# One-hots for the inverse of 32 experts' ranks: four tiles per VectorE instruction, unrolled, one product in four on VectorE

## The chip, the cores and the metric

The kernel runs on one core of a Trainium2 chip. The metric is the device time in microseconds (us) of one execution, given as the median of several runs. Times inside an execution come from a hardware profile of one of them. The engines of the core are TensorE (PE; its weight loads PEld), VectorE (DVE), ScalarE (ACT), GpSimd (POOL) and SyncE (SP), which issues most of the transfers.

## The reference, cut to what matters

A two-layer network on 16 images of 16 x 16 positions and 128 channels, so 8192 tokens of 128 numbers. Layer 0 is a grouped 3 x 3 convolution and a mixture of 32 experts, layer 1 a windowed attention and a mixture of 8 experts. The part around the change is the selection in the first mixture:

```python
k = 8192 // 32                                  # 256
Sm = softmax(xf @ W_router + b_router)          # 8192 x 32
G_ek, idx_ek = top_k(Sm.T, k)                   # each expert picks its 256 tokens
tokens = xf[idx_ek]                             # 32 x 256 x 128
act = silu(tokens @ W_up[group] + b_up)
Eout = act @ W_down[e] + b_down
y = zeros.at[idx_ek].add(G_ek * Eout)
```

So each expert needs the list of the 256 tokens for which it is chosen; the order inside a list doesn't matter.

## The kernel before, in words

The work runs in stages, each engine with its own instruction stream, tied by semaphores. The first layer's convolution and router come first (to about 80 us). Then the 256th largest gate of every expert is found by rounds of counting (to 131 us). Two running sums then give each chosen token its place from 0 to 255 in its expert's list (`n_above`), shifted so that a token that isn't chosen falls outside. TensorE turns the places into token-major order in `psum` banks 0 and 1, and VectorE splits them (L846, L848) into a high part `hi16` (place / 16, chosen or not) and a low part `lo16` (place mod 16), both f16, 32 tiles of 128 tokens by 32 experts.

Now the inverse is needed: for each expert and place, the token. It is computed by one-hots and matmuls, tile by tile (u = 0 to 31):

- VectorE, L856: `oh_hi`, 256 elements per partition (2 halves of the experts, 8 high values, 16 experts): is the high part of this token's place this one? L859: `oh_lo`, 512 elements (16 low values, 32 experts): the same for the low part.
- ScalarE, L1296: `oh_id` = `oh_hi` times the token's number, a scalar per partition from `cst`.
- TensorE, L1569: two matmuls of 128 x 256, one for each half of the experts, `oh_id` against `oh_lo`, adding up over the 32 tiles in `psum` banks 4 and 5.

These three streams run over a ring of four buffers for each one-hot. The semaphores: `b_ohhi` and `b_oh` count hi and lo one-hots, `b_ohid` ScalarE's products, `b_ohmm` the tiles that TensorE has finished, begun at 4 so that the first four tiles wait for nothing. VectorE and ScalarE run this part as a loop on the engine (`Fori`, 8 rounds of 4 tiles), in which the tile is addressed by a register; TensorE's part is written out.

After the last tile VectorE picks the matching experts (`picked` L863, `ids_f` L868, `ids_x` L871), TensorE sums them (L1575), VectorE writes `idx` (L875) and its rewritten form `idx_w` (L878 to L886). GpSimd waits for `idx` and starts 12 gathers of 128 rows (`fetch`, L524); further gathers alternate with the additions of the experts' rows to `y_even` and `y_odd` (L534). TensorE, ScalarE and VectorE work on the gathered rows in eight groups of four experts (transposes L1451, up products L1594, Silu L1306, down products L1604). Attention and the second mixture follow. ScalarE loads the table for Silu right behind its last scaled one-hot (L1299).

Other lines that are read for their durations: L1126 (a one-hot of the last sort, f16, 128 x 2048 or 128 x 1024) with its successor L1129; L1134 and L1176 (VectorE products with a scalar per partition); L1445 (ScalarE product with a scalar per partition). The tensor `scratch` is a large area that is shared by stages: it holds the counts before this part and the gathered rows after it.

Of the kernel before, what the change touches and what calls it, by code (L numbers as in the profile page):

```python
# [13 lines left out]
F16 = mybir.dt.float16  # L14
I32 = mybir.dt.int32
BF16 = mybir.dt.bfloat16
ALU = mybir.AluOpType
ACT = mybir.ActivationFunctionType
AX = mybir.AxisListType

P = 128
IMAGES, SIDE = 16, 16
TOKENS = IMAGES * SIDE * SIDE
TILES = TOKENS // P
BLOCKS = TILES // 4
# [5 lines left out]
EXPERTS_B, GROUPS_B = 32, 8  # L31
# [6 lines left out]
SCALE = HDIM ** -0.5  # L38
CHUNKS_C = [(0, 4), (4, 8), (8, 20), (20, 32)]
SUM_TILES = 2  # L40
EXPERTS_D, FF_D = 8, 384
GATE_ROWS = 32
CHUNKS_D = FF_D // P
# [113 lines left out]
def metaformer(nc, const_at, x, conv_w, conv_b, w_router, router_bias, w_up, up_bias, w_down,  # L157
               qkv_w, qk_bias, v_bias, rel_bias, mask, gate_w, w1, w3, w2, const, out):
    with ExitStack() as ctx:
        def sb(name, shape, dt=F32):  # L160
            return ctx.enter_context(nc.sbuf_tensor(name, shape, dt))
# [7 lines left out]
        psum = ctx.enter_context(nc.psum_tensor("psum", [P, 8, 512], F32))  # L169
# [12 lines left out]
        scratch = sb("scratch", [P, 2 * BLOCKS * PAD * PAD])  # L182
        xpad = scratch[:, :].rearrange("p (n a b) -> p n a b", n=IMAGES, a=PAD)
        cst = sb("cst", [P, const.shape[1]])
# [11 lines left out]
        def shared(pool_of, offset, shape, dt=F32):  # L196

            n = 1
            for d in shape[1:]:
                n *= d  # L200
            words = n // 2 if dt in (F16, BF16) else n
            v = pool_of[:, offset:offset + words]
            if dt != F32:
                v = v.bitcast(dt)
            if len(shape) > 2:
                names = "abcdefg"[:len(shape) - 1]
                v = v.rearrange(f"p ({' '.join(names)}) -> p {' '.join(names)}",
                                **{c: d for c, d in zip(names, shape[1:])})
            return v, offset + words
# [25 lines left out]
        k_x, at = shared(arena_b, 0, [P, 2, 4, 2 * WIN])  # L235
        q_t, at = shared(arena_b, at, [P, 2, P])
        v_x = sb("v_x", [P, 2, 2, 8, 2, HDIM + 1])
        score, at = shared(arena, 0, [P, 2, HEADS * WIN])
        prob, at = shared(arena, at, [P, 2, HEADS * WIN])
        prob_t, at = shared(arena, at, [P, 2, HEADS * WIN])  # L240
# [38 lines left out]
        oh_lane, at = shared(scratch, 0, [P, RUNS_D, P, COLS_D], F16)  # L279
# [15 lines left out]
        rows_d, at = shared(arena, 0, [P, ROWS_D, P])  # L295
        silu_d, at = shared(arena, at, [P, 3, FF_D])
        act_d, at = shared(arena, at, [P, 3, FF_D])
        yx_d, at = shared(arena, at, [P, OUT_D, 2, P])
        w2_t, at = shared(arena, at, [P, 4, CHUNKS_D, P])
# [14 lines left out]
        gate_bits, at = shared(scratch, 0, [P, 2, SEG], I32)  # L314
        digit, at = shared(scratch, at, [P, 2, SEG])
        low_key, at = shared(arena_b, 0, [P, SEG])
        rank_keys = (digit[:, 0], low_key)
        is_above, at = shared(arena_b, at, [P, 2, SEG], F16)
        signs16, at = shared(arena_b, at, [P, SEG + HALF], F16)
# [16 lines left out]
        hi16, at = shared(arena_b, 2 * SEG, [P, TILES, EXPERTS_B], F16)  # L336
        lo16, at = shared(arena_b, at, [P, TILES, EXPERTS_B], F16)
        slot_hi = sb("slot_hi", [P, 2, 8, 16], F16)
        slot_lo = sb("slot_lo", [P, 16, EXPERTS_B], F16)
        oh_hi = sb("oh_hi", [P, 4, 2, 8, 16], F16)  # L340
        oh_id = sb("oh_id", [P, 4, 2, 8, 16], F16)
        oh_lo = sb("oh_lo", [P, 4, 16, EXPERTS_B], F16)
        picked = sb("picked", [P, 2, 16, 16])
        ids_f = sb("ids_f", [P, 2, 16])
        ids_x = sb("ids_x", [P, 2, 8, 16])
# [3 lines left out]
        wu_sb, at = shared(arena, 0, [P, 2, FF_B])  # L349
        wd_sb, at = shared(arena, at, [P, 2, 4, 3, P])  # L350
        bu_sb = sb("bu_sb", [P, GROUPS_B, 3])
        act_b, _ = shared(arena_b, 0, [P, 2, 3, 512])
        y_b, at = shared(arena, at, [P, 2, 4, P])
# [31 lines left out]
        b_oh, b_ohmm, b_ids, b_idt, b_idx, b_int, b_key, b_digit, b_cand, b_sign, b_won, b_higher, b_nsum = (  # L385
            sem(f"b_{s}") for s in ("oh", "ohmm", "ids", "idt", "idx", "int", "key", "digit", "cand", "sign", "won",
                                    "higher", "nsum"))
# [7 lines left out]
        b_ohhi, b_ohid = sem("b_ohhi"), sem("b_ohid")  # L395
# [231 lines left out]
        def _(dve):  # L627
# [221 lines left out]
                                               ALU.add).then_inc(dve_seq, 1)  # L849
                dve_n.next()  # L850
            dve.wait_ge(dve_seq, dve_n.now())
            with dve.Fori(0, TILES // 4) as i:
                for k in range(4):
                    u, b = 4 * i + k, k
                    dve.wait_ge(b_ohmm, u + 1)
                    nc.vector.tensor_tensor(oh_hi[:, b], hi16[:, bass.ds(u, 1), :].rearrange("p o (h e) -> p (o h) e", h=2)  # L856
                                            .unsqueeze(2).to_broadcast([P, 2, 8, 16]),
                                            slot_hi[:], ALU.is_equal).then_inc(b_ohhi, 1)
                    nc.vector.tensor_tensor(oh_lo[:, b], lo16[:, bass.ds(u, 1), :].to_broadcast([P, 16, EXPERTS_B]),  # L859
                                            slot_lo[:], ALU.is_equal).then_inc(b_oh, 1)  # L860
            dve.wait_ge(b_ohmm, 4 + TILES)
            for h in range(2):
                nc.vector.tensor_tensor(picked[:, h], psum[:, 4 + h, 0:256].rearrange("p (l e) -> p l e", e=16),  # L863
                                        C("same_e16").unsqueeze(1).to_broadcast([P, 16, 16]),
# [33 lines left out]
            for g in range(GROUPS_B):  # L898
                if g + 1 < GROUPS_B:
                    group_rows(g + 1)  # L900
                b = g % 2
# [271 lines left out]
            for m, n in enumerate(ON_PE_F):  # L1173
                for j in range(4):
                    for k in range(2):
                        ins = nc.vector.tensor_scalar(diag_f[:, m, j, k, :], ident, weights_i[:, k, 4 * n + j:4 * n + j + 1],  # L1176
                                                      None, ALU.mult)
# [3 lines left out]
            for n in ENDS_F:  # L1181
                tiles = slice(4 * n, 4 * n + 4)
# [8 lines left out]
                for t in range(4 * n, 4 * n + 4):  # L1191
                    ins = nc.vector.scalar_tensor_tensor(x_tok[:, t, :], back1[:, t, :], weights_i[:, 0, t:t + 1],
                                                         x_tok[:, t, :], ALU.mult, ALU.add)
# [6 lines left out]
        def _(act):  # L1200
# [87 lines left out]
                    rank_round(1, k)  # L1288

            token0 = const_at["token_id"][0]  # L1290
            with act.Fori(0, TILES // 4) as i:
                for k in range(4):
                    u, b = 4 * i + k, k
                    act.wait_ge(b_ohhi, u + 1)
                    act.wait_ge(b_ohmm, u + 1)
                    nc.scalar.activation(oh_id[:, b].rearrange("p h a e -> p (h a e)"),  # L1296
                                         oh_hi[:, b].rearrange("p h a e -> p (h a e)"), ACT.Copy,
                                         scale=cst[:, bass.ds(token0 + u, 1)]).then_inc(b_ohid, 1)
            nc.scalar.activation(total[:, 0:1], inv[:, 0:1], ACT.Silu)  # L1299
            act.wait_ge(b_one, 1)  # L1300
            for g in range(GROUPS_B):
# [138 lines left out]
            for n in ENDS_F:  # L1440
# [3 lines left out]
                for t in range(4 * n, 4 * n + 4):  # L1444
                    ins = nc.scalar.activation(back2[:, t, :], back2[:, t, :], ACT.Copy, scale=weights_i[:, 1, t:t + 1])  # L1445
# [3 lines left out]
        def _(pe):  # L1449
# [110 lines left out]
            for g in range(8):  # L1560
                ins = transpose(psum[:, g // 4, P * (g % 4):P * (g % 4 + 1)], n_above[:, P * g:P * (g + 1)])
                if g % 4 == 3:
                    ins.then_inc(b_ptr, 1)
            pe.sem_inc(b_ohmm, 4)
            for u in range(TILES):
                pe.wait_ge(b_oh, u + 1)
                pe.wait_ge(b_ohid, u + 1)
                for h in range(2):
                    ins = nc.tensor.matmul(psum[:, 4 + h, 0:256], oh_id[:, u % 4, h].rearrange("p a e -> p (a e)"),  # L1569
                                           oh_lo[:, u % 4, :, 16 * h:16 * h + 16], start=u == 0, stop=u == TILES - 1)  # L1570
                ins.then_inc(b_ohmm, 1)

            pe.wait_ge(b_ids, 1)
# [304 lines left out]
```

## Time and profile before

| | |
|---|---|
| time, median of 3 runs | 691.21 us (690.84 to 692.69) |
| profiled execution: span from first to last instruction | 688.9 us (the page gives no other time of it) |
| PE, DVE, ACT, POOL busy | 70%, 55%, 54%, 51% of the span |
| mean granted TensorE clock | 0.829 of full speed |
| the part with the one-hots | about 146 to 164.5 us |

The shares of busy time are averages over stages that have different limits; none of them says what sets the end. That is read from the chain of waits, which is followed back from the last instruction, and inside a stage from the timeline. In the rows further down, a line such as `L856` is a line of the kernel, the tile names say what is written and read, and a bracket tells how long the engine was idle just before and what ended it. Durations of instructions that follow each other on VectorE or ScalarE overlap by some hundredths of a microsecond, so the distance from start to start is less than the duration.

### The profile page before, as it was taken

To read this page: it belongs to the slowest core of one execution; us is meant where nothing else is said; L and a number is where in the kernel's file an instruction comes from. 1 tells how busy PE (TensorE), PEld (TensorE's weight loads), DVE (VectorE), ACT (ScalarE), POOL (GpSimd) and SP (SyncE) were. 2 spreads that over 40 slices of the span, in tenths; PEclk is the share of its full clock that TensorE was granted. 3 is DMA by queue.
4 is the path that set the end of the run, shared out by engine and by line. 5 is a ranking of instruction groups with operands and counts; after the bars stand their busy time and mean duration, and the time that the engine had idled before them with its cause. 6 is when DMAs were issued, how large, how long until landed. Compare 5 with 4: busy or idle time off the path is not lost.

```text
span 688.9 us, 13865 instructions
## 1 busy us (share of the span) xinstructions
PE 480.5 (70%) x4937; PEld 372.9 (54%) x4937; DVE 380.1 (55%) x1045; ACT 372.9 (54%) x789; POOL 352.4 (51%) x352
## 2 busy tenths in 40 slices
PE   4998411154755572269999998925998888888854
PEld 1345400121543451146787876404998888787754
DVE  4586688997111112389999999886222121222146
ACT  2488466345212111138878776212787777777733
POOL 3000000001788878266888887002777777777750
PEclk9999555558788777558999999765899999999996
DMA  7012469000446543700000000545111111111229
GB/s 278 2 39 58 107 189 368 27 0 9 108 104 154 104 98 27 251 2 1 3 3 3 2 4 2 135 90 163 47 50 51 50 51 50 51 47 51 50 67 339
DMA packets 40770, 55.77 MB, mean 81 GB/s; under 512 B 10464, under 2 KB 31008, under 8 KB 40320
## 3 DMA queue, kind: packets, MB, share of 16 engines
q1 hardware_dynamic: 29584, 40.64, 18.6%
q0 software_dynamic: 10688, 14.04, 9.6%
q8 instruction: 40, 0.66, 0.4%
q10 hardware_dynamic: 432, 0.23, 0.1%
q14 instruction: 26, 0.21, 0.1%
HBM read 34.99 MB, written 19.89 MB: 80 GB/s over the span
## 4 chain that ended last, share of the span: by engine, by line
POOL 28%; PE 25%; issue 16%; DVE 13%; ACT 9%; DMA 9%; SPq 0%; POOLq 0%; DVEq 0%; ACTq 0%
POOL arena L580 6%; POOL results L610 6%; DMA arena<-normed,gather_i 5%; POOL arena L602 4%; PE psum L1479 4%; PE psum L1451 4%; POOL scratch L524 3%; PE psum L1781 3%; ACT arena_b L1277 2%; PE psum L1765 2%; PE psum L1771 2%; POOL v_x L570 2%; POOL x_tok L563 2%; POOL y_odd L534 2%; ACT arena_b L1275 2%
## 5 line engine op out<-in xcount | busy, mean ns | idle before, releaser
L524 POOL DMA_INDIRECT scratch<-table,idx x32 | 33.7, 1054 | 172.0 <-DVE idx L875 162.5
L1164 DVE TENSOR_TENSOR arena<-arena,psum 128x384 f32<-128x384 f32 x71 | 39.3, 554 | 146.6 <-PE psum L1771 146.6
L602 POOL DMA_INDIRECT arena<-normed,gather_i x71 | 73.7, 1037 | 62.2 <-DVE gather_i L1140 40.8
L610 POOL DMA_INDIRECT results<-arena,dest_i x71 | 72.7, 1024 | 23.8 <-issue 14.7
L1451 PE MATMUL psum<-cst,arena 128*128 128x128 f32 x327 | 57.0, 287 | 28.8 <-DMA arena<-normed,gather_i 25.9
L580 POOL TENSOR_TENSOR arena<-arena,peak 128x1024 f32<-128x1024 f32 x32 | 60.9, 1904 | 25.4 <-DVE peak L987 25.4
L1396 ACT COPY arena_b<-w_sb 128x768 f32 x71 | 58.6, 825 | 22.8 <-issue 21.7
L1765 PE MATMUL psum<-arena,arena_b 128*128 128x128 f32 x426 | 60.5, 279 | 0.0
L1451 PEld LDWEIGHTS psum<-cst,arena 128*128 128x128 f32 x327 | 39.7, 144 | 38.1 <-DMA arena<-normed,gather_i 30.8
L1771 PE MATMUL psum<-arena,arena_b 128*128 128x128 f32 x426 | 60.1, 278 | 0.0
L1781 PE MATMUL psum<-arena 128*128 128x128 f32 x426 | 59.2, 276 | 0.0
L1306 ACT ACTIVATE arena_b<-psum,bu_sb 128x512 f32<-128x512 f32 (+1 forms) x24 | 16.5, 686 | 78.7 <-PE psum L1594 78.7
L1765 PEld LDWEIGHTS psum<-arena,arena_b 128*128 128x128 f32 x426 | 54.6, 196 | 0.0
L1771 PEld LDWEIGHTS psum<-arena,arena_b 128*128 128x128 f32 x426 | 54.3, 195 | 0.0
L1781 PEld LDWEIGHTS psum<-arena 128*128 128x128 f32 x426 | 52.8, 191 | 0.0
L1410 ACT ACTIVATE arena<-psum 128x384 f32<-128x384 f32 x71 | 34.9, 491 | 20.2 <-PE psum L1765 20.2
L1451 PE MATMUL psum<-cst,xn 128*128 128x128 f32 x72 | 18.4, 325 | 34.8 <-ACT xn L1319 24.5
L1675 PEld LDWEIGHTS psum<-v_x,arena 128*64 128x64 f32 x1024 | 33.9, 142 | 12.0 <-issue 12.0
L987 DVE TENSOR_REDUCE peak<-arena 128x16 f32<-128x1024 f32 x32 | 39.0, 1220 | 1.1
L1451 PE MATMUL psum<-cst,scratch 128*128 128x128 f32 x40 | 9.9, 401 | 42.2 <-DMA scratch<-table,idx 34.9
L980 DVE TENSOR_TENSOR arena<-psum,rel 128x1024 f32<-128x1024 f32 x32 | 38.8, 1213 | 0.8 <-ACT arena L1341 0.8
L1418 ACT COPY arena<-psum 128x256 f32<-128x256 f32 (+1 forms) x71 | 25.9, 364 | 23.6 <-PE psum L1781 23.5
(263 smaller groups left out, 1140.1 us busy)
## 6 DMA issues: line engine op xcount, KB each, us to landing
arena<-in_w_down_dram SPq DMA_DIRECT2D x8, 768.0 KB, 4.6
w_sb<-in_w_dram SPq DMA_DIRECT2D x3, 1536.0 KB, 11.4
table<-extra SPq DMA_DIRECT2D x8, 256.0 KB, 2.3
y_even<-x_tok SPq DMA_DIRECT2D x16, 128.0 KB
y_odd<-zeros SPq DMA_DIRECT2D x4, 512.0 KB
normed<-extra SPq DMA_DIRECT2D x8, 256.0 KB, 2.3
x_image<-x_tok SPq DMA_DIRECT2D x16, 128.0 KB
x_tok<-x_image SPq DMA_DIRECT2D x1, 2048.0 KB, 8.4
```

The source lines that it names most:

```text
L524: nc.gpsimd.indirect_dma_start(out=rows_b[:, e // 4 % 4, e % 4, :], out_offset=None, in_=table[:, :], in_offset=bass.IndirectOffsetOnAxis( ...
L580: nc.gpsimd.tensor_tensor(v, v, peak[:, t % 2, :].unsqueeze(2).to_broadcast([P, HEADS, WIN]), ALU.subtract).then_inc(c_sub, 1)
L602: nc.gpsimd.indirect_dma_start(out=rows_d[:, t % ROWS_D, :], out_offset=None, in_=normed[:, :], in_offset=bass.IndirectOffsetOnAxis(ap=gat ...
L610: nc.gpsimd.indirect_dma_start(out=results[:, :], out_offset=bass.IndirectOffsetOnAxis(ap=dest_i[:, t:t + 1], axis=0), in_=yx_d[:, t % OUT ...
L980: nc.vector.tensor_tensor(score[:, b, :].rearrange("p (q n) -> p q n", q=4), psum[:, 2:6, 0:4 * WIN], rel[:, b, :].rearrange("p (q n) -> p ...
L987: nc.vector.tensor_reduce(peak[:, b, :], heads(score[:, b, :]), AX.X, ALU.max).then_inc(c_mx, 1)
L1164: nc.vector.tensor_tensor(act_d[:, b, :], silu_d[:, b, :], psum[:, 4 + b, 0:FF_D], ALU.mult).then_inc(e_act, 1)
L1396: nc.scalar.copy(w13_t[:, t % 3], w13_sb[:, bass.ds(e, 1), :, :] .rearrange("p e k h -> p (e k) h")).then_inc(e_w, 1)
L1451: return nc.tensor.transpose(dst, src, ident)
L1765: ins = nc.tensor.matmul(psum[:, 1 + b, c:c + P], w13_t[:, b, 0, c:c + P], x_t, start=True, stop=True)
L1771: ins = nc.tensor.matmul(psum[:, 4 + b, c:c + P], w13_t[:, b, 1, c:c + P], x_t, start=True, stop=True)
L1781: ins = nc.tensor.matmul(psum[:, 7 * (t % 2), 0:P], act_d[:, t % 3, P * k:P * (k + 1)], w2_t[:, t % 4, k, :], start=k == 0, stop=k == CHUN ...
```

## The change

VectorE makes the hi one-hots of four tiles in one instruction (128 x 1024), and the lo one-hots in another (128 x 2048). Two buffers of four tiles take the place of four buffers of one tile; they lie in `scratch` now. The scaled one-hots of three of the four tiles stay on ScalarE (`IDS_ACT = 3`), that of the fourth goes to VectorE, as a `tensor_scalar` behind the lo one-hots. The loops on the engines are written out, and the scalars are addressed directly. VectorE and, with it, ScalarE wait for TensorE to be done with the block two before.

```diff
--- before.py
+++ after.py
@@ -38,6 +38,7 @@
 SCALE = HDIM ** -0.5
 CHUNKS_C = [(0, 4), (4, 8), (8, 20), (20, 32)]
 SUM_TILES = 2
+IDS_ACT = 3
 EXPERTS_D, FF_D = 8, 384
 GATE_ROWS = 32
 CHUNKS_D = FF_D // P
@@ -337,9 +338,9 @@
         lo16, at = shared(arena_b, at, [P, TILES, EXPERTS_B], F16)
         slot_hi = sb("slot_hi", [P, 2, 8, 16], F16)
         slot_lo = sb("slot_lo", [P, 16, EXPERTS_B], F16)
-        oh_hi = sb("oh_hi", [P, 4, 2, 8, 16], F16)
-        oh_id = sb("oh_id", [P, 4, 2, 8, 16], F16)
-        oh_lo = sb("oh_lo", [P, 4, 16, EXPERTS_B], F16)
+        oh_hi, at = shared(scratch, 0, [P, 2, 4, 2, 8, 16], F16)
+        oh_id, at = shared(scratch, at, [P, 2, 4, 2, 8, 16], F16)
+        oh_lo, at = shared(scratch, at, [P, 2, 4, 16, EXPERTS_B], F16)
         picked = sb("picked", [P, 2, 16, 16])
         ids_f = sb("ids_f", [P, 2, 16])
         ids_x = sb("ids_x", [P, 2, 8, 16])
@@ -849,16 +850,28 @@
                                                ALU.add).then_inc(dve_seq, 1)
                 dve_n.next()
             dve.wait_ge(dve_seq, dve_n.now())
-            with dve.Fori(0, TILES // 4) as i:
-                for k in range(4):
-                    u, b = 4 * i + k, k
-                    dve.wait_ge(b_ohmm, u + 1)
-                    nc.vector.tensor_tensor(oh_hi[:, b], hi16[:, bass.ds(u, 1), :].rearrange("p o (h e) -> p (o h) e", h=2)
-                                            .unsqueeze(2).to_broadcast([P, 2, 8, 16]),
-                                            slot_hi[:], ALU.is_equal).then_inc(b_ohhi, 1)
-                    nc.vector.tensor_tensor(oh_lo[:, b], lo16[:, bass.ds(u, 1), :].to_broadcast([P, 16, EXPERTS_B]),
-                                            slot_lo[:], ALU.is_equal).then_inc(b_oh, 1)
-            dve.wait_ge(b_ohmm, 4 + TILES)
+            token0 = const_at["token_id"][0]
+
+            def onehots(n):
+                b, tiles = n % 2, slice(4 * n, 4 * n + 4)
+                if n > 1:
+                    dve.wait_ge(b_ohmm, 4 * (n - 1))
+                nc.vector.tensor_tensor(oh_hi[:, b].rearrange("p k h a e -> p (k h) a e"),
+                                        hi16[:, tiles, :].rearrange("p k (h e) -> p (k h) e", h=2).unsqueeze(2)
+                                        .to_broadcast([P, 8, 8, 16]),
+                                        slot_hi[:, 0:1].to_broadcast([P, 8, 8, 16]), ALU.is_equal).then_inc(b_ohhi, 1)
+                nc.vector.tensor_tensor(oh_lo[:, b], lo16[:, tiles, :].unsqueeze(2).to_broadcast([P, 4, 16, EXPERTS_B]),
+                                        slot_lo[:].unsqueeze(1).to_broadcast([P, 4, 16, EXPERTS_B]),
+                                        ALU.is_equal).then_inc(b_oh, 1)
+                at = token0 + 4 * n + IDS_ACT
+                dve.wait_ge(b_ohhi, n + 1)
+                nc.vector.tensor_scalar(oh_id[:, b, IDS_ACT].rearrange("p h a e -> p (h a e)"),
+                                        oh_hi[:, b, IDS_ACT].rearrange("p h a e -> p (h a e)"), cst[:, at:at + 1], None,
+                                        ALU.mult).then_inc(b_oh, 1)
+
+            for n in range(BLOCKS):
+                onehots(n)
+            dve.wait_ge(b_ohmm, TILES)
             for h in range(2):
                 nc.vector.tensor_tensor(picked[:, h], psum[:, 4 + h, 0:256].rearrange("p (l e) -> p l e", e=16),
                                         C("same_e16").unsqueeze(1).to_broadcast([P, 16, 16]),
@@ -1288,14 +1301,16 @@
                     rank_round(1, k)
 
             token0 = const_at["token_id"][0]
-            with act.Fori(0, TILES // 4) as i:
-                for k in range(4):
-                    u, b = 4 * i + k, k
-                    act.wait_ge(b_ohhi, u + 1)
-                    act.wait_ge(b_ohmm, u + 1)
-                    nc.scalar.activation(oh_id[:, b].rearrange("p h a e -> p (h a e)"),
-                                         oh_hi[:, b].rearrange("p h a e -> p (h a e)"), ACT.Copy,
-                                         scale=cst[:, bass.ds(token0 + u, 1)]).then_inc(b_ohid, 1)
+            for n in range(BLOCKS):
+                b = n % 2
+                act.wait_ge(b_ohhi, n + 1)
+                if n > 1:
+                    act.wait_ge(b_ohmm, 4 * (n - 1))
+                for k in range(IDS_ACT):
+                    at = token0 + 4 * n + k
+                    nc.scalar.activation(oh_id[:, b, k].rearrange("p h a e -> p (h a e)"),
+                                         oh_hi[:, b, k].rearrange("p h a e -> p (h a e)"), ACT.Copy,
+                                         scale=cst[:, at:at + 1]).then_inc(b_ohid, 1)
             nc.scalar.activation(total[:, 0:1], inv[:, 0:1], ACT.Silu)
             act.wait_ge(b_one, 1)
             for g in range(GROUPS_B):
@@ -1561,13 +1576,14 @@
                 ins = transpose(psum[:, g // 4, P * (g % 4):P * (g % 4 + 1)], n_above[:, P * g:P * (g + 1)])
                 if g % 4 == 3:
                     ins.then_inc(b_ptr, 1)
-            pe.sem_inc(b_ohmm, 4)
             for u in range(TILES):
-                pe.wait_ge(b_oh, u + 1)
-                pe.wait_ge(b_ohid, u + 1)
+                n, k = divmod(u, 4)
+                pe.wait_ge(b_oh, 2 * n + (1 if k < IDS_ACT else 2))
+                if k < IDS_ACT:
+                    pe.wait_ge(b_ohid, IDS_ACT * n + k + 1)
                 for h in range(2):
-                    ins = nc.tensor.matmul(psum[:, 4 + h, 0:256], oh_id[:, u % 4, h].rearrange("p a e -> p (a e)"),
-                                           oh_lo[:, u % 4, :, 16 * h:16 * h + 16], start=u == 0, stop=u == TILES - 1)
+                    ins = nc.tensor.matmul(psum[:, 4 + h, 0:256], oh_id[:, n % 2, k, h].rearrange("p a e -> p (a e)"),
+                                           oh_lo[:, n % 2, k, :, 16 * h:16 * h + 16], start=u == 0, stop=u == TILES - 1)
                 ins.then_inc(b_ohmm, 1)
 
             pe.wait_ge(b_ids, 1)
```

## Rows read from the trace of the kernel before

**Rows 1.** Chain of waits in order of time, 140 to 172 (start us, us, what).
```profile
143.77 0.69 DVE arena_b L848
...
145.09 0.70 DVE arena_b L848
...
163.97 0.14 issue
...
168.55 1.20 POOL scratch L524
```

**Rows 2.** Table of waits, 164 to 300 (total us, times, longest).
```profile
POOL scratch L524 <- DVE idx L875: 162.5, 1, 162.5
```

**Rows 3.** Timeline of VectorE, 142 to 149 (start us, us, engine line op [idle before]).
```profile
143.05 0.69 DVE L846 TENSOR_SCALAR arena_b<-psum 128x512 f16<-128x512 f32 x1 [0.67 <-PE psum L1451]
...
146.15 0.29 DVE L856 TENSOR_TENSOR oh_hi<-arena_b,slot_hi 128x256 f16<-128x256 f16 x1 [0.37 <-DVE arena_b L848]
...
146.90 0.29 DVE L856 TENSOR_TENSOR oh_hi<-arena_b,slot_hi 128x256 f16<-128x256 f16 x1
...
147.45 0.28 DVE L856 TENSOR_TENSOR oh_hi<-arena_b,slot_hi 128x256 f16<-128x256 f16 x1
147.65 0.42 DVE L859 TENSOR_TENSOR oh_lo<-arena_b,slot_lo 128x512 f16<-128x512 f16 x1
147.99 0.28 DVE L856 TENSOR_TENSOR oh_hi<-arena_b,slot_hi 128x256 f16<-128x256 f16 x1
```

**Rows 4.** Timeline of all engines, 136 to 155: ScalarE's scaled one-hots.
```profile
146.58 0.51 ACT L1296 ACTIVATE oh_id<-oh_hi,cst 128x256 f16<-128x256 f16 x1 [16.91 <-DVE oh_hi L856]
...
147.33 8.03 ACT L1296 ACTIVATE oh_id<-oh_hi,cst 128x256 f16<-128x256 f16 x15 [0.24 <-DVE oh_hi L856]
```

**Rows 5.** Timeline of all engines, 162 to 165.3; last, line L1569 by itself (min/median/max).
```profile
163.04 0.28 DVE L856 TENSOR_TENSOR oh_hi<-arena_b,slot_hi 128x256 f16<-128x256 f16 x1
...
164.10 0.38 PE L1569 MATMUL psum<-oh_lo,oh_id 128*128 128x256 f16 x2 [0.16 <-ACT oh_id L1296]
...
L1569 PE MATMUL psum<-oh_lo,oh_id x64: 269/270/421, 147.2 to 164.2; 128*128 128x256 f16 x64
```

**Rows 6.** Groups by line, 144 to 168 (busy us, mean ns | idle before, releaser).
```profile
L1296 ACT ACTIVATE oh_id<-oh_hi,cst 128x256 f16<-128x256 f16 x32 | 16.2, 508 | 18.0 <-DVE oh_hi L856 17.2
...
L863 DVE TENSOR_TENSOR picked<-psum,cst 128x256 f32<-128x256 f32 x2 | 0.8, 418 | 0.9 <-PE psum L1569 0.9
```

**Rows 7.** Timeline of VectorE, 460 to 474.5: the one-hots of the last sort.
```profile
462.39 1.22 DVE L1126 TENSOR_TENSOR scratch<-conv_t,slot_lane 128x2048 f16<-128x2048 f16 x1
463.52 0.75 DVE L1129 TENSOR_TENSOR arena<-scratch,token_h 128x1152 f16<-128x1152 f16 x1
...
469.88 0.68 DVE L1126 TENSOR_TENSOR scratch<-conv_t,slot_lane 128x1024 f16<-128x1024 f16 x1
470.48 0.45 DVE L1129 TENSOR_TENSOR arena<-scratch,token_h 128x576 f16<-128x576 f16 x1
```

**Rows 8.** Products with a scalar per partition on VectorE: timelines 460 to 474.5, 664 to 673.9.
```profile
472.57 0.24 DVE L1134 TENSOR_SCALAR tile_digit<-cst,tile_e 128x9 bf16<-128x9 f32 x1
...
663.75 4.40 DVE L1176 TENSOR_SCALAR w_sb<-cst,weights_i 128x128 f32<-128x128 f32 x21
```

**Rows 9.** ScalarE with a scalar per partition: timeline 672 to 674, and line L1445.
```profile
672.45 1.28 ACT L1445 ACTIVATE scratch<-scratch,weights_i 128x128 f32<-128x128 f32 x4 [7.53 <-DMA scratch<-results]
...
L1445 ACT ACTIVATE scratch<-scratch,weights_i x20: 385/386/403, 672.4 to 684.3; 128x128 f32<-128x128 f32 x20
```

**Rows 10.** Stretches (busy us (x) of PE, PEld, DVE, ACT, POOL, granted clock, DMA).
```profile
147.20:153.00 5.80, 5.60 (x22) 1.50 (x22) 5.80 (x22) 5.38 (x11) 0.00 (x0) 0.50 0.00 1
153.00:164.50 11.50, 8.24 (x44) 2.70 (x42) 10.65 (x40) 10.89 (x22) 0.00 (x0) 1.00 0.00 0
...
175.00:178.00 3.00, 1.83 (x5) 1.22 (x6) 0.69 (x1) 0.00 (x0) 2.11 (x3) 0.50 0.23 55
```

**Rows 11.** Timeline of all engines, 160 to 182: the first group.
```profile
179.46 0.69 ACT L1306 ACTIVATE arena_b<-psum,bu_sb 128x512 f32<-128x512 f32 x1 [13.99 <-PE psum L1594]
```

## The prediction

> **What bounds the kernel now.** I read the chain of waits around the change first. From the last conversion to f16 of the ranks (L848, ends 145.79) it goes through VectorE's one-hots and TensorE's products to ScalarE's scaled one-hot of the last tile, 0.14 of issue, TensorE's products with it, then `picked`, `ids_x`, `idx` and GpSimd's first gather at 168.55 [rows 1]. The table of waits shows that GpSimd had stood 162.5 us for `idx` [rows 2]: its other four conditions were met long before, and nothing that a transfer or a weight load does in this stretch sets the end. Whatever time `idx` comes earlier, the first gather comes earlier, and all behind it waits for that. So the stage from 145.79 to TensorE's last product, which ends at 164.10 + 0.38 = 164.48 [rows 5] (18.7 us, 2.7% of the span), is on the path one for one, and it alone changes.
>
> Inside it the timeline of VectorE shows what sets the pace. The hi one-hot (L856) starts at 147.45, the lo (L859) at 147.65, the next hi at 147.99: 0.20 and 0.34, without idle time [rows 3]. From 147.45 (third tile) to 163.04 (last) there are 29 steps, 0.5375 each [rows 3, 5]. ScalarE's product lasts 0.508 and looks just as full, but it follows VectorE: x15 take 8.03, and (8.03 - 0.508) / 14 = 0.537 is VectorE's step [rows 4, 6]. TensorE is not the limit: at the end two matmuls of a tile span 0.38, 0.107 from start to start, and it waits 0.16 for ScalarE in each tile [rows 5]. VectorE is the bound, ScalarE close behind it.
>
> **The part that goes.** Of the old stage I count from the first hi, 146.15, to TensorE's end at 164.48: 18.33. Ahead of it VectorE idles 0.37 between L848 and the loop, where L848 follows the L846 that it waits for by 0.03 [rows 1, 3]: entering the loop costs 0.34. The first step takes 0.75 instead of 0.54 [rows 3]; that is in the 18.33.
>
> **VectorE's new block of four tiles.** Three instructions.
> - Hi: 128x1024 f16, TENSOR_TENSOR is_equal with a repeated operand. L1126 does just that kind in the last sort: the 1024 form starts at 469.88 and its successor at 470.48, so 0.60 from start to start.
> - Lo: 128x2048 f16. The same line from 462.39 to 463.52: 1.13 [rows 7]. Against today's 4 x 0.5375 = 2.15 these two need 1.73; the 0.42 are the fixed parts of six instructions. The new operands keep an innermost run of 16 or 32 neighbours, as the old ones do.
> - The scaled one-hot of the fourth tile: TENSOR_SCALAR 128x256 f16 with a scalar per partition. No row has it. Nearest from below: 128x9 bf16, 0.238 [rows 8], which leaves 0.16 from start to start if 0.08 overlap as between hi (0.29 long) and lo. From above: the same 0.238 plus 247 elements at the rate of f32 products (L863: 256 elements in 0.418 against hi's 0.28 for as many at twice the rate, so about 0.27 for 256, 1.06 ns each [rows 3, 6]) less 0.08: 0.42. The diagonals (L1176, 128x128 f32, scalar per partition) take 4.40 for 21, 0.206 apart [rows 8]. I take 0.21, the kind and scalar being the same.
> The block is T = 0.60 + 1.13 + 0.21 = 1.94, bounds 1.89 to 2.15. Its waits are free: hi's completion is signalled while lo runs, before the product needs it.
>
> The Trainium skill (VectorE: DVE Perf Modes, "The perf-mode tier table") gives tensor_scalar on 16-bit SBUF data four elements a cycle. With the 151 fixed cycles of its section on the errata that is an estimate of 0.22 us for the product, 0.14 apart, so T = 1.87 and a gain 0.5 us larger than the sum below; no run here shows that form yet.
>
> **ScalarE** makes three products per block. Its own spacing shows in L1445, same function with a scalar per partition, 128 elements: 0.386 long, four in 1.28, so 0.298 apart, 0.09 less than its duration [rows 9]. For 0.508 that is 0.42; the old 0.537 is the upper bound. Three need 1.3 to 1.6, under T: hidden, except in the last block.
>
> **TensorE** has 8 matmuls per block: 0.86 at 0.107, 1.70 at half clock (0.213, twice that; the longest of them, 0.42, is last [rows 5]), below T. Two buffers suffice: it ends a block at most 3.87 after the block's hi began (below), and hi two blocks on comes at 3.88, so not even the half clock makes VectorE wait notably.
>
> **The tail grows**, and this the sum must pay. Today the last tile's hi starts at 163.04 and TensorE ends 1.44 later [rows 5]. In the new last block, counted from its hi: hi lands at 0.68; ScalarE starts 0.15 later (hi lands 146.44, product 146.58 [rows 3, 4]) and its third product lands at 0.83 + 2 x 0.42 + 0.51 = 2.18. Lo lands at 0.60 + 1.22 = 1.82, VectorE's product at 2.02. TensorE starts at 1.96, does eight matmuls 0.107 apart (the third tile's are due at 2.39, after 2.18 + 0.14) and ends at 1.96 + 0.75 + 0.27 = 2.98. With ScalarE at 0.537 apart it is 3.14; at half clock 1.96 + 7 x 0.213 + 0.42 = 3.87 (the 0.14 from ScalarE or VectorE to TensorE as in the chain).
>
> **The sum.** New stage: 7 x 1.94 + 2.98 = 16.56, against 18.33: 1.77. The loop's entry: 0.34. Together 2.1 us. In the trace TensorE would end at 145.82 + 16.56 = 162.38. ScalarE's table load for Silu (1.28) moves with the end of its products; its first use is at 179.46 [rows 11], so it stays hidden. The one-hots lie in the scratch that held the counts, dead by then. The profiled span, 688.9, becomes 686.8. The page gives no other time for this execution; 2.3 us lie between its span and the median of the runs, 691.21, and I keep them: 691.21 - 2.1 = **689.1 us**. That is 0.3% faster, which is about what can be told here from no change (2.07 us): a border case.
>
> **What goes into the range.** The product's bounds move T by -0.05 to +0.21, the gain by +0.35 to -1.5. ScalarE's spacing: -0.16. If the 0.34 is not the loop's: -0.34. Half clock to the end: -0.9. All bad together leave no gain.
>
> **Rivals.**
> 1. *TensorE stays at half clock.* The table of stretches shows granted 0.50 (1.2 GHz) until 153, 1.00 (2.4 GHz) from there, after 5.8 us of matmuls [rows 10]. Before the rise it did two matmuls of 0.213 in every 0.54, and the level then held with two of 0.107. The new products come in bursts of eight: 1.70 of every 1.94 at half clock, 0.86 at full clock and then a pause of one us. For: the pauses, longer than any in the stage now. Against: the work in each 1.94 is no less than now. Price: 0.89 in the tail and 0.4 as VectorE then waits a little for buffers; gain 0.8, 690.4 us. The Trainium skill (TensorE: Matmul & The Clock Gate, "The HAM clock gate") has the throttled clock as the default that activity releases, and in "HAM oscillation" warns of bursts with waits of 3 to 5 us between them; the pauses here would be about 1, so by that rule too this is the lesser chance.
> 2. *The one-hot loses its double rate (slower than before).* Wider instructions with a repeated outer dimension could run at one element per 1.04 ns. An element costs 0.53 ns more: hi 0.60 + 0.54 = 1.14, lo 1.13 + 1.07 = 2.20, T = 3.55. The tail becomes 1.14 + 2.28 + 0.14 + 1.02 = 4.58; stage 7 x 3.55 + 4.58 = 29.4, 11.1 longer, less 0.34: 702.0 us. It decides once the block takes over 1.94 + 0.30 = 2.24. Against: L1126 holds the rate at 2048 elements with a repeated operand [rows 7].
> 3. *VectorE's product is dear.* A scalar per partition, a wait in front, 0.42 or somewhat more: gain 0.6, 690.6 us. For: no row of the form. Against: L1176 at 0.206.
> 4. *The cheap case.* Product 0.16 or less, straight code without a bubble at either engine: gain 2.6, 688.6 us.
> 5. *It is given back behind the stage.* The clock was again 0.50 from 175 to 178, where the first group's products begin [rows 10]; coming 2 us earlier, they may meet the rise that follows later relative to themselves, which would cost 1 to 2 us: about 690.7 us. Nothing says that this goes one way more than the other.
>
> **How the numbers follow.** Forecast (gain 1.5 to 2.6): 0.61. Rival 1: 0.11. Rival 2: 0.04. Rival 3: 0.07. Rival 4: 0.09. Rival 5: 0.08. The range: forecast and rivals 1, 3, 4 and 5, with the 0.4 us by which the lowest run lies under the median: 687.9 to 690.9. Faster by over 0.3% is half of the forecast's, a little more, plus rival 4 and some of rival 5's other side: 0.47. Slower by over 0.3%: rival 2 and a little scatter, 0.05. The rest, 0.48, is within 0.3%.
>
> **What would show it.** In the changed profile: hi 0.68, lo 1.22, product about 0.29 long; block starts 1.94 apart; the first hi within 0.05 of L848's end; VectorE without idle time until the last block; ScalarE waiting for hi in each block, TensorE for lo; `picked` 2.1 us earlier, likewise the first gather, and everything from there to the end at the same distance. I am wrong if block starts are over 2.1 apart, if the granted clock is 0.50 at the last products, or if the gather comes 2 us earlier and the end does not.

## The result, and the profile after

The changed kernel took 689.9 us (median of 21 runs), the kernel before 692.69 (21 runs beside them; the three runs shown first had 691.21). The ratio is 0.9959, 95% interval [0.9943, 0.9976]: 2.8 us faster, between 1.7 and 3.9. The forecast was 2.1 us and 689.1 us. Two repetitions gave 0.996 [0.9932, 0.9987] and 0.9966 [0.9941, 0.9991]. The run that was first profiled took 764 us, because in it TensorE's granted clock stayed at 0.50 through attention (320 to 460 us), far behind the change, and two of 29 runs of the kernel before were as long (766 and 769 us). So the rows below are of a repetition of the changed kernel (span 685.9), whose one-hots have the same times.

The chain of waits of the changed kernel around the change (start us, us, what):

```profile
145.20 0.70 DVE arena_b L849
145.90 0.02 issue
145.92 0.69 DVE scratch L859
146.62 1.14 DVE scratch L863
147.75 0.20 DVE scratch L868
147.95 0.60 DVE scratch L859
...
159.55 0.60 DVE scratch L859
160.15 1.15 DVE scratch L863
161.30 0.05 issue
161.34 1.06 PE psum L1585 x8
162.40 0.02 issue
162.43 0.77 DVE picked L876 x2
...
166.58 1.20 POOL scratch L525
```

It answers to [rows 1]. The chain no longer passes through ScalarE at all: it is hi (L859), lo (L863), product (L868) on VectorE, eight times, then the last eight matmuls. What was L848 is L849 now, 0.02 ahead of the first hi instead of 0.37. To compare kernels I take one stretch that starts with the last L849 (L848 before) and ends where `picked` starts, and call it the stage: 145.09 to 164.52 was 19.43 us, 145.20 to 162.43 is 17.23. The gather starts 21.38 after L849, against 168.55 - 145.09 = 23.46. Between `picked` and the gather lie four matmuls in f32 (L1591, L1575 before) that fall outside the stage: they take 0.63 us at full clock and 1.05 at half, 0.92 in the profile of before, so the gather's start also moves by up to 0.4 with the clock, whatever the one-hots do.

The groups by line of the same kernel, 144 to 168 (busy us, mean ns | idle before, releaser), answer to [rows 6]:

```profile
L1585 PE MATMUL psum<-scratch 128*128 128x256 f16 x64 | 10.8, 326 | 7.6 <-DVE scratch L863 7.4
L1311 ACT ACTIVATE scratch<-scratch,cst 128x256 f16<-128x256 f16 x24 | 10.4, 497 | 21.3 <-DVE scratch L859 21.3
L863 DVE TENSOR_TENSOR scratch<-arena_b,slot_lo 128x2048 f16<-128x2048 f16 x8 | 9.8, 1221 | 0.0
...
L859 DVE TENSOR_TENSOR scratch<-arena_b,slot_hi 128x1024 f16<-128x1024 f16 x8 | 5.5, 685 | 0.0
L868 DVE TENSOR_SCALAR scratch<-scratch,cst 128x256 f16<-128x256 f16 x8 | 2.2, 280 | 0.0
```

VectorE is never idle (0.0 in all three), and both others wait for it. The three durations 0.685, 1.221 and 0.280 are the forecast's 0.68, 1.22 and 0.29.

### The profile page after: what moved, and what is told of

The parts are those of the page before. It is cut to its first block, busy times and chain, and to the rows that moved or that the text cites. A ratio compares the mean times of both kernels' runs of the same rounds, so it can differ in the third digit from the quotient of the medians.

```text
span 762.3 us, 13588 instructions
## 1 busy us (share of the span) xinstructions
PE 552.5 (72%) x4937; PEld 433.1 (57%) x4937; DVE 379.2 (50%) x1005; ACT 368.8 (48%) x781; POOL 350.6 (46%) x352
## 4 chain that ended last, share of the span: by engine, by line
POOL 26%; issue 22%; PE 20%; DVE 14%; DMA 10%; ACT 7%; SPq 1%; POOLq 0%; DVEq 0%; ACTq 0%
POOL arena L581 7%; DMA arena<-normed,gather_i 5%; POOL results L611 5%; PE psum L1494 4%; PE psum L1466 3%; POOL arena L603 3%; PE psum L1797 3%; POOL scratch L525 3%; PE psum L1781 2%; ACT arena_b L1290 2%; POOL v_x L571 2%; PE psum L1787 2%; POOL x_tok L588 2%; ACT arena_b L1288 2%; POOL x_tok L564 1%
## 5 line engine op out<-in xcount | busy, mean ns | idle before, releaser
L1466 PE MATMUL psum<-cst,arena 128*128 128x128 f32 x327 | 80.4, 384 | 29.0 <-DMA arena<-normed,gather_i 27.2
L611 POOL DMA_INDIRECT results<-arena,dest_i x71 | 72.6, 1023 | 23.6 <-issue 14.1
L1466 PEld LDWEIGHTS psum<-cst,arena 128*128 128x128 f32 x327 | 61.1, 201 | 37.7 <-DMA arena<-normed,gather_i 30.6
L1691 PEld LDWEIGHTS psum<-v_x,arena 128*64 128x64 f32 x1024 | 52.7, 208 | 22.3 <-ACT arena L1364 20.9
L1347 ACT ACTIVATE arena_b<-psum,qb_scaled 128x128 f32<-128x128 f32 x32 | 11.7, 367 | 105.3 <-PE psum L1646 105.3
L1691 PE MATMUL psum<-v_x,arena 128*64 128x18 f32 x1024 | 56.1, 262 | 0.7 <-DVE att L1010 0.4
L1008 DVE RECIPROCAL inv_sum<-psum 128x16 f32<-128x16 f32 x32 | 8.2, 255 | 77.4 <-PE psum L1691 77.4
L1466 PE MATMUL psum<-cst,xn 128*128 128x128 f32 x72 | 21.9, 374 | 32.5 <-ACT xn L1334 21.2
L1425 ACT ACTIVATE arena<-psum 128x384 f32<-128x384 f32 x71 | 34.9, 491 | 19.9 <-PE psum L1781 19.9
L588 POOL TENSOR_TENSOR x_tok<-x_tok,att 128x128 f32<-128x128 f32 x32 | 14.5, 455 | 58.6 <-DVE att L1010 58.6
```

What stands on the lines that cost most here:

```text
L611: nc.gpsimd.indirect_dma_start(out=results[:, :], out_offset=bass.IndirectOffsetOnAxis(ap=dest_i[:, t:t + 1], axis=0), in_=yx_d[:, t % OUT ...
L1425: nc.scalar.activation(silu_d[:, t % 3, :], psum[:, 1 + t % 3, 0:FF_D], ACT.Silu).then_inc(e_silu, 1)
L1466: return nc.tensor.transpose(dst, src, ident)
L1691: ins = nc.tensor.matmul(psum[WIN * w:WIN * (w + 1), 0, P + n * pair:P + n * (pair + 1)], prob_t[:, b, P * pair + WIN * w:P * pair + WIN * ...
```

## The experiments

In what follows "stage" is the stretch just defined, read from one profile of each kernel; it repeats (17.22 and 17.23 in two profiles of the changed kernel) unless TensorE's clock differs. Whole times scatter much more (687.5 to 694.3 over the repetitions of the changed kernel), and the profiles show some of where: the last L849 starts anywhere from 145.1 to 147.9, before any line of the change has run, and from the gather to the end it takes 518 to 523 us. Differences of 1 us are therefore told by the stage, not by the time.

**changed_again**: the changed kernel, no edit.

> The changed kernel once more. Theory (one for one): the stage from the first hi to TensorE's last product is 16.5 us, the first gather comes 2.2 us earlier than before, the time is 2.2 us under the kernel before. Rival (given back behind the stage): the same stage, but the end less than 1 us earlier.

Stage 17.23, gather 2.08 earlier relative to L849, ratio 0.996 [0.9932, 0.9987], which is 2.8 us under before. From the gather to the end it took 519.3 us, 520.3 before. In between, though, not everything moves with the gather. The first group's up products (L1594 before, L1610 now) and GpSimd's first addition, in the kernel before and then here:

```profile
177.28 4.34 PE L1594 MATMUL psum<-xt,arena 128*128 128x512 f32 x6 [0.78 <-DVE xt L895]
185.95 1.62 POOL L534 DMA_INDIRECT y_even<-arena,idx_w  x1 [1.60 <-DVE arena L907]
...
175.34 5.41 PE L1610 MATMUL psum<-xt,arena 128*128 128x512 f32 x6 [0.78 <-DVE xt L908]
185.07 1.62 POOL L535 DMA_INDIRECT y_even<-arena,idx_w  x1 [2.71 <-DVE arena L920]
```

In both kernels the granted clock rose from 0.50 to 1.00 about 35.3 us after the last L848 or L849, though the gather had come 2.08 earlier here. So more of the six products ran at half clock, they took 1.07 longer, and the first addition came 18.49 after the gather instead of 17.40: of the lead of 2.08 only 1.0 was left there. At the last addition (276.05 before, 273.68 here) it was 2.5 again. Why it came back I didn't find out; in that stretch the profiles scatter by 1 us and more.

**unrolled_only**: the kernel before, loops written out.

```diff
-            with dve.Fori(0, TILES // 4) as i:
+            for i in range(TILES // 4):
                 for k in range(4):
                     u, b = 4 * i + k, k
-                    dve.wait_ge(b_ohmm, u + 1)
+                    if u > 3:
+                        dve.wait_ge(b_ohmm, u - 3)
...
-            with act.Fori(0, TILES // 4) as i:
+            for i in range(TILES // 4):
```

> The kernel before, with only the two loops on the engines written out; one-hots and products tile by tile as before. Theory (the loop costs its entry and a slow first step, nothing per round): first hi 0.03 behind L848, steps of 0.5375 from the first on, stage from first hi to TensorE's end 18.1 us, idx 0.55 us earlier, time 0.5 us under before. Rival (register addresses hold up every step): steps of 0.50 or less, idx 1.5 us or more earlier, so that the unrolling alone is most of the gain.

The timeline of its VectorE:

```profile
147.45 0.69 DVE L848 SCALAR_TENSOR_TENSOR arena_b<-arena_b,psum 128x512 f16<-128x512 f16 x1
148.17 0.29 DVE L857 TENSOR_TENSOR oh_hi<-arena_b,slot_hi 128x256 f16<-128x256 f16 x1
148.38 0.42 DVE L860 TENSOR_TENSOR oh_lo<-arena_b,slot_lo 128x512 f16<-128x512 f16 x1
148.72 0.28 DVE L857 TENSOR_TENSOR oh_hi<-arena_b,slot_hi 128x256 f16<-128x256 f16 x1
...
164.81 0.32 DVE L857 TENSOR_TENSOR oh_hi<-arena_b,slot_hi 128x256 f16<-128x256 f16 x1
...
166.23 0.76 DVE L864 TENSOR_TENSOR picked<-psum,cst 128x256 f32<-128x256 f32 x2 [0.77 <-PE psum L1570]
```

The first hi stands 0.03 behind L848, the first step is 0.55, and (164.81 - 148.72) / 30 = 0.536 is the step in the loop as well (0.538). Stage 18.78, 0.65 less than before. The loop cost its entry (0.34) and one slow step (0.20), as expected; its other 30 steps together cost 0.05. Ratio 0.9984 [0.9954, 1.0015], no difference that the time can show. Of the 2.20 us, then, 0.65 is the unrolling and 1.55 the four-tile instructions less what the product on VectorE and the longer tail cost.

**all_products_scalar**: the changed kernel, without the product on VectorE.

```diff
-IDS_ACT = 3
+IDS_ACT = 4
...
-                at = token0 + 4 * n + IDS_ACT
-                dve.wait_ge(b_ohhi, n + 1)
-                nc.vector.tensor_scalar(oh_id[:, b, IDS_ACT].rearrange("p h a e -> p (h a e)"),
-                                        oh_hi[:, b, IDS_ACT].rearrange("p h a e -> p (h a e)"), cst[:, at:at + 1], None,
-                                        ALU.mult).then_inc(b_oh, 1)
...
-                pe.wait_ge(b_oh, 2 * n + (1 if k < IDS_ACT else 2))
+                pe.wait_ge(b_oh, n + 1)
```

> The changed kernel with all four products of a block on ScalarE (IDS_ACT = 4). Theory (VectorE is the bound, ScalarE's products are 0.40 apart): block 0.60 + 1.13 = 1.73, ScalarE 1.6 in it; tail 0.68 + 0.15 + 3 x 0.40 + 0.51 + 0.14 + 0.38 = 3.06; stage 7 x 1.73 + 3.06 = 15.2 us, 1.3 us less than the changed kernel, time 3.5 us under before. Rival (ScalarE's spacing is the 0.537 of the kernel before, so a quarter had to leave it): block 2.15, stage 18.6 us, no faster than before.

Its timeline, ScalarE and VectorE:

```profile
150.77 1.71 ACT L1306 ACTIVATE scratch<-scratch,cst 128x256 f16<-128x256 f16 x4
...
152.12 0.69 DVE L859 TENSOR_TENSOR scratch<-arena_b,slot_hi 128x1024 f16<-128x1024 f16 x1 [0.24 <-PE psum L1580]
152.73 1.22 DVE L863 TENSOR_TENSOR scratch<-arena_b,slot_lo 128x2048 f16<-128x2048 f16 x1
```

Four products in 1.71: they are (1.71 - 0.51) / 3 = 0.40 apart, not 0.537. The block is 1.73 to 1.74 and the stage 16.21, 1.0 less than the changed kernel's. So the third part of the change, the quarter of the products on VectorE, works against the other two: it adds 0.20 to each block of the engine that sets the pace, to relieve one that had room. Of the 1.3 expected, 0.24 is missing in the bracket above: the third block's hi waited for TensorE to free one of the two buffers, at half clock. In the time the step is not seen: ratio 0.996 [0.9936, 0.9984].

**lo_twice**: the changed kernel, each lo one-hot made a second time, unread.

```diff
+                dve.wait_ge(dve_seq, dve_n.now())
+                nc.vector.tensor_tensor(again_lo[:], lo16[:, tiles, :].unsqueeze(2).to_broadcast([P, 4, 16, EXPERTS_B]),
+                                        slot_lo[:].unsqueeze(1).to_broadcast([P, 4, 16, EXPERTS_B]),
+                                        ALU.is_equal).then_inc(dve_seq, 1)
+                dve_n.next()
```

> The changed kernel with each lo one-hot made a second time into a tile that nobody reads. Theory (VectorE's block sets the pace and the stage is on the path one for one): block 1.93 + 1.13 = 3.06, idx 8 x 1.13 = 9.0 us later than in the changed kernel, time 9.0 us over it (6.8 over before), plus up to 0.8 if the longer pauses keep TensorE at half clock. Rival (something behind the stage absorbs shifts): idx 9.0 us later and the end clearly less.

Ratio 1.0109 [1.0073, 1.0146] to before, 7.5 us; with the changed kernel at 0.996 beside it that is 10.3 us more; the two intervals, some 2.5 and 1.9 us to either side, leave it at about 7 to 13. The gather moved from 21.38 to 31.31 behind L849, 9.93. What is lost in the stage is lost in the time, as far as that interval can tell. (Both kernels reach the first addition late, 18.55 and 18.49 after the gather, so this pair can't show what the clock does to the first group.) 9.1 of the 9.93 is the eight extra instructions; the other 0.84 is the last eight matmuls, 1.90 instead of 1.06, and shows in the stretches of this kernel (busy us (x) of PE, PEld, DVE, ACT, POOL, granted clock, DMA):

```profile
148.80:160.00 11.20, 7.55 (x32) 4.16 (x32) 11.20 (x16) 5.11 (x12) 0.00 (x0) 0.50 0.00 0
160.00:172.20 12.20, 7.55 (x32) 4.12 (x32) 10.44 (x14) 5.51 (x12) 0.00 (x0) 0.50 0.00 0
```

With eight matmuls in every 3.06 us TensorE stayed at 0.50 (1.2 GHz) all through; in changed_again, with the same eight in 1.93, it was 0.50 until 153 and 0.99 on average from 153 to 163.

**two_products_each**: two of four products on VectorE.

```diff
-IDS_ACT = 3
+IDS_ACT = 2
...
+                for k in range(IDS_ACT, 4):
```

> The changed kernel with two of four products on VectorE (IDS_ACT = 2). Theory (each product moved to VectorE costs 0.20 per block, whatever ScalarE does): block 2.13, from the last L849 to picked 17.2 + 1.4 = 18.6 us. Rival (ScalarE's chain set the tail, so moving more off it helps): 17.2 us or less.

The block is (162.58 - 147.67) / 7 = 2.13, 0.20 more for the one product moved, as the theory had it. The stage is 19.43, not 18.6; the rival is refuted all the more. (It is the stage of the kernel before to the hundredth, by chance.) Stretches of this kernel, the last one the last eight matmuls:

```profile
156.00:160.00 4.00, 2.03 (x16) 1.34 (x16) 4.00 (x8) 1.81 (x4) 0.00 (x0) 1.00 0.00 0
160.00:164.00 4.00, 2.09 (x16) 1.40 (x16) 4.00 (x9) 1.61 (x4) 0.00 (x0) 1.00 0.00 0
164.30:166.40 2.10, 1.89 (x8) 1.04 (x8) 0.51 (x4) 1.41 (x2) 0.00 (x0) 0.53 0.00 0
```

The clock had risen, but behind pauses of 1.08 us it fell again just ahead of the last eight, which took 1.89 instead of 1.05. That is the missing 0.84.

**lo_slot_f32**: the changed kernel with one constant in f32.

```diff
-        slot_lo = sb("slot_lo", [P, 16, EXPERTS_B], F16)
+        slot_lo = sb("slot_lo", [P, 16, EXPERTS_B])
```

> The changed kernel with the constant slot_lo in f32 instead of f16, so that the lo one-hot of four tiles has one f32 operand. Theory (the 16-bit operands carry the double rate, the number of tiles does not): lo 2.29 instead of 1.22 us, block 3.0, from the last L849 to picked 17.2 + 8 x 1.07 = 25.8, plus 0.9 if TensorE stays at half clock as in lo_twice. Rival (one 16-bit operand is enough): lo stays 1.22.

Timeline of its VectorE:

```profile
152.27 2.28 DVE L863 TENSOR_TENSOR scratch<-arena_b,slot_lo 128x2048 f16<-128x2048 f16 x1
...
154.67 0.68 DVE L859 TENSOR_TENSOR scratch<-arena_b,slot_hi 128x1024 f16<-128x1024 f16 x1
```

Lo takes 2.28, the block 3.0, the stage 26.59 (26.7 expected, with TensorE at half clock again: 1.90 for the last eight). 700.5 us in one run. One operand in f32 beside two in f16 is enough to lose the double rate, and this constant is worth 9.4 us of the stage, 0.84 of them the half clock in the tail.

**three_buffers** and **three_buffers_taper**: all products on ScalarE, three buffers (`oh_id` in a tile of its own, since the shared area can't hold all), and in the second kernel also the last block of four split in two.

```diff
+ONEHOT_BLOCKS = [(4 * n, 4 * n + 4) for n in range(7)] + [(28, 30), (30, 32)]
+ONEHOT_BUFS = 3
...
-                if n > 1:
-                    dve.wait_ge(b_ohmm, 4 * (n - 1))
+                if n >= ONEHOT_BUFS:
+                    dve.wait_ge(b_ohmm, ONEHOT_BLOCKS[n - ONEHOT_BUFS][1])
```

> All products on ScalarE, three buffers, eight blocks of four tiles. Theory (the 0.24 idle of VectorE ahead of the third block was a wait for a buffer): no idle time of VectorE between blocks, 16.0 us from the last L849 to picked. Rival (it was something else, such as fetching instructions): the 0.24 stays, 16.2 us.

Stage 15.87 (one run, 687.8 us), blocks 1.74 apart throughout, no idle time: the 0.24 was the buffer.

> All products on ScalarE, three buffers instead of two, and the last block of four tiles split into two of two. Theory (VectorE's element count sets the pace; the stall for a buffer at half clock cost 0.24, and the tail is lo plus eight matmuls, shorter with two tiles): from the last L849 to picked 16.2 - 0.24 - 0.35 = 15.6 us, against 19.4 before and 17.2 in the changed kernel; time 3.8 us under before. Rival (ScalarE at 0.43 per product is the bound already): no less than 16.1 us.

Stage 15.75, not 15.6: the split gave 0.12 of 0.35. The last lo landed at 162.74 and `picked` started 0.90 later, where lo to `picked` with two tiles should take 0.7 (0.05 to TensorE, 0.59 for four matmuls, 0.04 back); ScalarE's 32 products ended only at 149.34 + 13.74 = 163.08. So the rival was half right: once VectorE needs 1.74 per block, ScalarE at 0.43 per product is nearly the bound, and it is the one that ends last. Ratio 0.9927 [0.9899, 0.9955].

**last_on_vector**: as the taper, and the product of the last tile alone on VectorE.

```diff
+            dve.wait_ge(b_ohhi, n + 1)
+            nc.vector.tensor_scalar(oh_id[:, b, k].rearrange("p h a e -> p (h a e)"),
+                                    oh_hi[:, b, k].rearrange("p h a e -> p (h a e)"), cst[:, at:at + 1], None,
+                                    ALU.mult).then_inc(b_oh, 1)
```

> Three buffers, split last block, and the product of the very last tile (one of 32) on VectorE behind its last lo one-hot; the other 31 on ScalarE. Theory (in three_buffers_taper ScalarE's last product ended the stage): from the last L849 (here L850) to picked 15.5 us, 0.25 less; time 4 us under before and 1.8 us under the changed kernel. Rival (TensorE's matmuls behind lo ended it): 15.75 us as without.

> The changed kernel beside last_on_vector on the same chip. Theory: from the last L849 to picked 17.2 us, time 2.2 us under before, 1.8 us over last_on_vector. Rival: the two cannot be told apart.

Stage 15.57, 0.18 less than the taper, 3.9 less than before: a product on VectorE pays once, where VectorE has nothing left to do. Ratio 0.9959 [0.9933, 0.9986], beside 0.9966 [0.9941, 0.9991] of the changed kernel. Both are faster than before; which of the two is faster the times don't tell, nor do they confirm the 0.9927 of the taper, which differs from this kernel by one instruction. By the stage alone it beats both kernels, by 3.9 and 1.7 us.

The stage isn't all, however. Behind L850 the gather starts after 19.73, as in three_buffers (19.73), since here the four matmuls behind `picked` ran at half clock (1.05 against 0.75). And the first addition comes 38.6 behind L850 here, but 37.3 in three_buffers and 37.2 in the taper, where the clock rose earlier in the first group: 31.8 and 31.4 us behind L850 against 34.5 here.

The stage of changed_beside was 17.98, not 17.2. Its stretches:

```profile
158.00:160.00 2.00, 1.09 (x9) 0.74 (x10) 2.00 (x4) 1.38 (x4) 0.00 (x0) 1.00 0.00 0
160.00:162.00 2.00, 1.11 (x9) 0.77 (x10) 2.00 (x5) 1.37 (x4) 0.00 (x0) 1.00 0.00 0
162.00:164.00 2.00, 1.88 (x9) 1.04 (x9) 1.97 (x4) 1.35 (x5) 0.00 (x0) 0.50 0.00 0
```

The same kernel, and in this execution the clock fell at about 162, behind pauses of 0.89 us, and cost 0.75 in the tail. In the two other profiles of the changed kernel it held to the last product.

## Why the prediction was right, and where it wasn't

Step by step, with what the profile gave:

| step | forecast | measured |
|---|---|---|
| hi, start to start | 0.60 | 0.60 to 0.61 |
| lo, start to start | 1.13 | 1.14 |
| product on VectorE, start to start | 0.21 (0.16 to 0.42) | 0.19 to 0.20 |
| block T | 1.94 | 1.93 |
| loop's entry | 0.34 | 0.34 |
| slow first step | in the 18.33 | 0.2 |
| ScalarE's spacing | 0.42 (to 0.54) | 0.40 |
| tail, last hi to TensorE's end | 2.98 | 162.40 - 159.46 = 2.94 |
| stage from first hi to TensorE's end | 16.56 | 162.40 - 145.92 = 16.48 |
| gain at `picked` | 2.1 | 2.20 |
| gain at the gather | 2.1 | 2.08 (2.49 in the first profile, 1.74 in changed_beside) |
| first addition behind the gather | as before (17.40) | 18.49 (18.34, 18.06) |
| gain in the time | 2.1 | 2.8 (1.7 to 3.9) |

The reason is the right one inside the stage: VectorE's element count and fixed parts set its pace, and both could be read from rows of a later stage that does the same kind of one-hot. A shift of 9.93 us passed from the stage to the time within what can be told (lo_twice). But "everything from there to the end at the same distance" from the gather was not seen: the first addition came 0.7 to 1.1 us later behind it (rival 5, below). So the 2.8 us of the time confirm the gain within their interval; they don't confirm its path behind the gather. The tail is shorter than forecast by 0.04: a one-hot that landed reached TensorE 0.05 later, not 0.14 (the 0.14 is the step from ScalarE to TensorE, in the chain of the kernel before), and the eight matmuls took 1.06, not 1.02. ScalarE started 0.05 behind hi, not 0.15, which nothing waited for.

- *The product's price.* I took it from the f32 diagonals, 0.21. It is 0.280 long and 0.20 apart, within 0.01. Against the 128x9 form of [rows 8] it is 0.04 us longer for 247 elements more, but that form reads f32 and writes bf16, so no slope can be taken from the two. The Trainium skill (VectorE: DVE Perf Modes, "The perf-mode tier table") gives this form four elements a cycle, from which the prediction estimated 0.22 with the page's 151 fixed cycles. The measured 0.28 decides; which part of the estimate is short, no run here shows.
- *Rival 1, half clock,* was named as one case for the whole stage with a chance of 0.11. It is real, but comes otherwise: the clock rises and may fall again between bursts. Once in three profiles of the changed kernel (changed_beside) it took 0.75 us: there the granted clock at the last products was 0.50, which the prediction had named as a sign of being wrong, and the stage was shorter by 1.45 only. The "against" of that rival (the work in each 1.94 us is no less than now) was a weak argument: the kernel before has the same work in the same time and pauses of 0.16 only.
- *Rival 2, the lost double rate,* didn't occur at 2048 elements with a repeated outer dimension; lo_slot_f32 shows one thing that would have brought it about, an operand in f32, at 9.4 us in the stage.
- *Rival 3 and 4* were bounds on the product; it lay near the cheap end. *Rival 5,* the gain given back in the first group, was right in its mechanism and got a chance of 0.08: the clock rose at about the same time behind L849 as before, so the group met it later relative to itself. In the three profiles of the changed kernel the first addition came 18.34, 18.49 and 18.06 after the gather, against 17.40. At the end it isn't seen: a time gained of 1.7 to 3.9 lies above the 1.0 to 1.5 that these three profiles still had at the first addition, and 519.3 us from gather to end stand against 520.3, within a scatter of some 5 us. What made up for it stays open.
- *What I didn't ask.* I worked out that ScalarE needs 1.3 for three products in a block of 1.94, and that VectorE pays 0.21 for the fourth, and did not draw the conclusion that four products on ScalarE (1.7) would fit a block of 1.73. The profile of before held all the numbers for it ([rows 7, 9]). all_products_scalar is 1.0 us shorter in the stage.
- The price of scatter: a gain of 2.1 us was called a border case, and so it stayed. The interval [0.9943, 0.9976] contains the 0.997 that was set as the bound.

## What to carry to other kernels

Where an engine runs many small instructions back to back, subtract from each duration what one element more costs (two rows of different width give it) and count the fixed parts: here 0.07 us each, six of them saved per block, 0.42 of 2.15 us. Before moving work off an engine that looks full, take its true spacing from a place where nothing feeds it slowly: ScalarE's 0.537 was VectorE's pace, its own was 0.40. Wider pieces make the last piece's tail longer and the next engine's work come in bursts; price both, the tail from the last piece's landing and the bursts at half clock. And look where the clock rises in the stage behind: work that arrives earlier under a half clock may finish no earlier.

## What the runs showed of the hardware

- Eight matmuls of 128x256 f16 every 1.74 us (pauses of 0.66 once the clock had risen) held 2.4 GHz to the last product in four profiles of four; every 1.93 us (pauses 0.89) in two of three; every 2.13 us (1.08) the clock fell ahead of the last block in the one profile there is; every 3.0 to 3.06 us it never rose. I had expected either a rise that lasts or none.
- In the first group behind the gather the granted clock went from 0.50 to 1.00 between 34.5 and 35.3 us after the last L849 (L848 or L850) in seven profiles, although the gather came anywhere from 19.7 to 23.5 after it: before, unrolled_only, all_products_scalar, last_on_vector and the three of the changed kernel. In three_buffers and the taper, with the gather at 19.7 and 19.9, it went up at 31.8 and 31.4, in two_products_each, with the gather at 23.6, at 37.9. What decides between these times is not shown.
- A loop on VectorE cost 0.34 us at its entry, 0.2 in its first step and 0.05 in its 30 later steps together, although each tile was addressed by a register.
- A product of 128x256 f16 by a scalar per partition takes VectorE 0.28 us and ScalarE 0.50; from start to start 0.20 and 0.40 (0.43 on ScalarE where 32 of them follow each other, in three_buffers).
